# A graph layer with 120,000 edges: edge blocks of 128 in place of 256, and two of eight scalings of a group on ACT

## What was changed

An edge block is 128 edges, one unit, so a sum takes one gathered unit and one matmul in place of two. There are 938 blocks and 967 pairs, padded to 968, in 32 groups of 8, 29 x 32, 20 and 12. In each full group ACT scales quads 6 and 7, in four halves over the slots 4 to 7 of its period; DVE scales the other six. The table of pairs has twice the entries and is made in two halves. The order of DVE's period stays: `add(a, 4, ...)`, now four additions, comes after `chain_maxima`.

```diff
-BLK = 2
+BLK = 1
 EBLOCKS = -(-N_EDGES // (BLK * UNIT))
 PAIRS = EBLOCKS + TILES - 1
-GB = 16
+GB = 32
 GU = GB * BLK
-SIZES = [4] + [GB] * ((PAIRS - 18) // GB) + [14]
+SIZES = [8] + [GB] * ((PAIRS + 1 - 40) // GB) + [20, 12]
 QUAD = 4
...
-                def place_pairs():
+                def place_pairs(half):
...
-        ACT_AT = {quad: n + 1 for n, quad in enumerate(ACT_SCALES)}
+        ACT_Q = (6, 7)
+        ACT_AT = {quad: n + 1 + (LAST2 - 1) * len(ACT_Q) for n, quad in enumerate(ACT_SCALES)}
         def by_act(g, j):
-            return isinstance(g, int) and (g, j) in ACT_AT
+            if isinstance(g, int) and (g == 0 or g >= LAST2):
+                return (g, j) in ACT_AT
+            return j in ACT_Q
...
-                each_period(pool, gather_features, GBUFS + 1, GROUPS - 2)
+                each_period(pool, gather_features, GBUFS + 1, GROUPS - 3)
...
-                def scale(g, r, j):
-                    for u in range(j * QUAD, (j + 1) * QUAD):
+                def scale(g, r, j, halves=(0, 1)):
+                    half = QUAD // 2
+                    for u in range(j * QUAD + halves[0] * half, j * QUAD + (halves[-1] + 1) * half):
                         for h in range(HEADS):
                             feat = gath[:, r, u, h * HD:(h + 1) * HD]
                             ins = act.activation(feat, feat, ACT.Copy, scale=gath[:, r, u, D + h:D + h + 1])
-                    ins.then_inc(scaled_act, 1)
+                    if halves[-1] == 1:
+                        ins.then_inc(scaled_act, 1)
...
                             copy(g + 2, s + 2 - SLOTS_Q)
+                        if s >= 4 and (not isinstance(g, int) or 0 < g < LAST2):
+                            if s == 4:
+                                act.wait_ge(exp_ready, g + 1)
+                            scale(g, r, ACT_Q[s // 2 - 2], (s % 2,))
...
                     if by_act(g, j):
-                        pe.wait_ge(scaled_act, ACT_AT[g, j])
+                        pe.wait_ge(scaled_act, act_scaled(g, j))
                     else:
                         pe.wait_ge(scaled, scaled_quads(g, j))
```

More of the change, by code:

```diff
@@ L55 @@
 BASES = [sum(SIZES[:g]) for g in range(GROUPS)]
-assert sum(SIZES) == PAIRS and all(n % 2 == 0 and 0 < n <= GB for n in SIZES)
+assert sum(SIZES) == PAIRS + 1 and all(n % 4 == 0 and 0 < n <= GB for n in SIZES)
 QUAD = 4
+ROW_AT = 32
 BIG = 1.0e38
@@ L133, in pair_numbers @@
     for g in range(GROUPS):
-        n[g, :SIZES[g]] = BASES[g] + np.arange(SIZES[g])
-    return np.broadcast_to(n.reshape(1, GROUPS * GB), (TILES - 1, GROUPS * GB))
+        n[g, :SIZES[g]] = np.minimum(BASES[g] + np.arange(SIZES[g]), PAIRS)
+    return np.broadcast_to(n.reshape(1, GROUPS * GB), (ROW_AT + 1, GROUPS * GB))
 class Chain:
@@ L263, in node_stage @@
         stair = t("stair", [steps, 1])
-        numbers = t("numbers", [steps, GROUPS * GB])
+        numbers = t("numbers", [ROW_AT + 1, GROUPS * GB])
         passed = t("passed", [steps, GROUPS * GB])
-        at_pair = t("at_pair", [P, GROUPS, GB])
-        row = t("row", [1, GROUPS * GB])
+        at_pair = t("at_pair", [P, GROUPS // 2, GB])
+        row = t("row", [ROW_AT + 1, GROUPS // 2 * GB])
         meta = t("meta_n", [P, 2, 3 * UNIT], I32)
@@ L272, in node_stage @@
         psW = ctx.enter_context(nc.psum_tensor("psW", [P, 512], F32))
-        assert GROUPS * GB <= 512
+        PLACE = GROUPS // 2
+        assert 2 * PLACE == GROUPS and PLACE * GB <= 512
         cst_in, attn_in, last_in = sem("cst_in"), sem("attn_in"), sem("last_in")
@@ L290, in node_stage @@
         pairs_ready = sem("pairs_ready")
+        psW_read = sem("psW_read")
         counts_ready, counted, passed_ready, placed = sem("counts_ready"), sem("counted"), sem("passed_ready"), sem("placed")
@@ L373, in _ @@
                         if i + 5 == COLUMNS[0]:
-                            sp.wait_ge(pairs_ready, 1)
+                            sp.wait_ge(pairs_ready, 2)
                         if g >= 2 and part == 0:
@@ L432, in pass_pairs @@
                     step(dve.tensor_tensor(stair[:], psW[0:steps, 0:1], cst[0:steps, C_NUMBER:C_NUMBER + 1], ALU.add))
-                    dve.tensor_scalar(passed[:], numbers[:], stair[:], None, ALU.is_gt).then_inc(passed_ready, 1)
-                def place_pairs():
[L437 to L441, removed]
+                    dve.tensor_scalar(passed[:], numbers[0:steps], stair[:], None, ALU.is_gt).then_inc(passed_ready, 1)
@@ new lines, in place_pairs @@
+                def place_pairs(half):
+                    here = slice(half * PLACE * GB, (half + 1) * PLACE * GB)
+                    groups = slice(half * PLACE, (half + 1) * PLACE)
+                    dve.wait_ge(placed, half + 1)
+                    flat = sb["pair_tile"][:].rearrange("p g b -> p (g b)")[:, here]
+                    dve.tensor_copy(flat, psW[0:1, 0:PLACE * GB])
+                    dve.tensor_tensor(row[ROW_AT:], numbers[ROW_AT:, here], psW[ROW_AT:ROW_AT + 1, 0:PLACE * GB], ALU.subtract)
+                    step(dve.tensor_tensor(at_pair[:], psW[:, 0:PLACE * GB].rearrange("p (g b) -> p g b", b=GB),
+                                           cst[:, C_MASKB:C_MASKB + GB].unsqueeze(1).to_broadcast([P, PLACE, GB]), ALU.mult))
+                    dve.sem_inc(psW_read, 1)
+                    dve.tensor_scalar(sb["pair_row"][:].rearrange("p g b -> p (g b)")[:, here], row[ROW_AT:], float(BLK * HEADS), None,
@@ L442, in place_pairs @@
                                       ALU.mult).then_inc(pairs_ready, 1)
[L443 to L446, removed]
+                    step(dve.tensor_reduce(sb["tile_of"][:, groups], at_pair[:], AX.X, ALU.add))
@@ L448, in rows_of @@
+                    step(dve.tensor_scalar(sb["tile_off"][:, groups], sb["tile_of"][:, groups], -float(P), None, ALU.mult))
                 def rows_of(g):
@@ L520, in _ @@
                     if i == PLAN0 + 1:
-                        place_pairs()
+                        place_pairs(0)
+                    if i == PLAN0 + 3:
+                        place_pairs(1)
                     if i in COLUMNS:
@@ L621, in _ @@
                         pe.wait_ge(passed_ready, 1)
-                        pe.matmul(psW[:, 0:GROUPS * GB], ones[0:steps, :], passed[:], start=True, stop=True).then_inc(placed, 1)
+                        pe.matmul(psW[:, 0:PLACE * GB], ones[0:steps, :], passed[:, 0:PLACE * GB], start=True, stop=True).then_inc(placed, 1)
+                    if i == PLAN0 + 2:
+                        pe.wait_ge(psW_read, 1)
+                        pe.matmul(psW[:, 0:PLACE * GB], ones[0:steps, :], passed[:, PLACE * GB:], start=True, stop=True).then_inc(placed, 1)
 def edge_stage(nc, sb, edges, feats, xb, wr, br):
@@ L743, in edge_stage, with act_scaled @@
         ACT_SCALES = [(LAST2, j) for j in range(3, SIZES[LAST2] // PQ)] + [(LAST, j) for j in range(2, SIZES[LAST] // PQ, 2)]
-        ACT_AT = {quad: n + 1 for n, quad in enumerate(ACT_SCALES)}
+        ACT_Q = (6, 7)
+        ACT_AT = {quad: n + 1 + (LAST2 - 1) * len(ACT_Q) for n, quad in enumerate(ACT_SCALES)}
         def by_act(g, j):
-            return isinstance(g, int) and (g, j) in ACT_AT
+            if isinstance(g, int) and (g == 0 or g >= LAST2):
+                return (g, j) in ACT_AT
+            return j in ACT_Q
+        def act_scaled(g, j):
+            if isinstance(g, int) and g >= LAST2:
+                return ACT_AT[g, j]
+            return g * len(ACT_Q) - (len(ACT_Q) - ACT_Q.index(j) - 1)
         def scaled_quads(g, j):
+            if isinstance(g, int) and g == 0:
+                return j + 1
             if not isinstance(g, int) or g < LAST2:
-                return quads_before(g) + j + 1
-            return quads_before(g) + j + 1 - sum(quad <= (g, j) for quad in ACT_SCALES)
+                return g * (SLOTS_Q - len(ACT_Q)) - (SHORT // PQ - len(ACT_Q) + sum(q <= j for q in ACT_Q) - j - 1)
+            return quads_before(g) + j + 1 - (LAST2 - 1) * len(ACT_Q) - sum(quad <= (g, j) for quad in ACT_SCALES)
         with nc.Block() as block:
@@ L1972, in build @@
             "tile_off": keep("tile_off", [P, GROUPS]),
-            "pair_tile": keep("pair_tile", [1, GROUPS, GB], I32),
-            "pair_row": keep("pair_row", [1, GROUPS, GB], I32),
             "reset": keep("reset", [P, GBUFS, UNIT + 1]),
@@ L1982, in build @@
         }
+        pair_table = keep("pair_table", [ROW_AT + 1, GROUPS, GB], I32)
+        sb["pair_tile"], sb["pair_row"] = pair_table[0:1], pair_table[ROW_AT:]
         node_stage(nc, sb, ins["x"], ins["conv"], ins["conv_t"], ins["attn"], ins["attn_rows"], ins["edges"], ins["numbers"], feats, slots_x,
```

## The computation

```python
feat_all = einsum('ni,rhid->rnhd', layernorm(x), conv_weights)   # node stage
feat_src_e = feat_all[edge_type, edge_src]
e = leaky_relu(el + er)                # el, er: one logit a head, of source and destination
m = segment_max(e, edge_dst)
ex = exp(e - m[edge_dst])
alpha = ex / segment_sum(ex, edge_dst)[edge_dst]
h = segment_sum(alpha[..., None] * feat_src_e, edge_dst) + h_bias
...
x = x + h
x = x + ffn(layernorm(x))              # 8 experts, top 2, hidden 1024
```

## The kernel as it stood

| what | us |
|---|---|
| median of three runs | 2083.51 (2082.49 to 2087.15) |
| the profiled execution, its own time | 2082.85 |
| its span in the profile | 2081.0 |
| PE busy | 1788.6 (86%) |
| DVE busy | 1124.5 (54%) |
| ACT busy | 866.7 (42%) |
| POOL busy | 1143.8 (55%) |
| from 250 to 1500 us, in the edge stage: PE, DVE, ACT, POOL busy of 1250 | 1019.1, 851.8, 610.6, 947.1 |
| granted TensorE clock in that stretch (1 is full speed) | 0.79 |

### One profiled run, no edit

How to read it: one execution, slowest core, us unless ns; L and a number is a source line. 1 busy time by engine, 2 the same in 40 slices (tenths; PEclk the granted TensorE clock), 3 DMA queues, 4 the chain that set the end, 5 groups by cost and what they waited for, 6 DMA issues and landing times. The chain is left out here.

```text
span 2081.0 us, 34365 instructions
## 1 busy us (share of the span) xinstructions
PE 1788.6 (86%) x9138; PEld 1549.5 (74%) x9139; DVE 1124.5 (54%) x3075; ACT 866.7 (42%) x2347; POOL 1143.8 (55%) x1164
## 2 busy tenths in 40 slices
PE   8999877888878888887887888788867999999997
PEld 6888766676766777676676777667657889899886
DVE  6323245767766766776776677677685412112111
ACT  2222453544544444454454445445665422222221
POOL 4100277777777777777777777777614632211222
PEclk9999856877888788887887778788877999999999
DMA  7453344444444444444444444443429887877863
GB/s 252 180 192 148 137 110 110 115 111 109 111 112 110 109 113 111 109 111 113 110 110 113 110 110 112 111 111 106 129 71 330 287 252 247 245 244 248 249 215 92
DMA packets 121155, 315.49 MB, mean 152 GB/s; under 512 B 27047, under 2 KB 71335, under 8 KB 106180
## 3 DMA queue, kind: packets, MB, share of 16 engines
q0 software_dynamic: 60192, 149.24, 27.8%
q1 hardware_dynamic: 60836, 164.88, 23.0%
HBM read 257.36 MB, written 57.71 MB: 151 GB/s over the span
## 5 line engine op out<-in xcount | busy, mean ns | idle before, releaser
L787 POOL DMA_INDIRECT gath<-feats,idxT x996 | 951.9, 956 | 488.9 <-issue 294.7
L1137 PE MATMUL psP<-gath,hot 128*128 128x260 f32 x1992 | 602.8, 455 | 38.5 <-DVE gath L894 38.0
L1137 PEld LDWEIGHTS psP<-gath,hot 128*128 128x128 f32 x1992 | 428.3, 226 | 114.1 <-issue 39.9
L1034 ACT COPY hotT<-psOT 128x512 f32<-128x512 f32 x249 | 144.8, 582 | 442.2 <-PE psOT L1096 441.5
L1024 ACT ACTIVATE hot<-cst,ndlT 128x128 f32<-128x128 f32 x996 | 317.5, 393 | 4.7 <-PEq L325 4.7
L1121 PEld LDWEIGHTS psE<-er,hotT 128*128 128x128 f32 x1992 | 298.8, 228 | 26.6 <-issue 24.2
L1121 PE MATMUL psE<-er,hotT 128*128 x1992 | 295.5, 297 | 16.4 <-DVE er_e L818 16.4
L894 DVE TENSOR_TENSOR gath<-gath,psA 128x1024 f32<-128x1024 f32 x241 | 291.5, 1220 | 10.2 <-ACT gath L1062 2.6
L903 DVE TENSOR_TENSOR acc<-acc,psP 128x260 f32 x498 | 210.9, 424 | 151.3 <-PE psP L1137 60.5
L1479 POOL DMA_INDIRECT out<-acc,node x66 | 103.4, 1567 | 313.9 <-DMA out<-acc,node 165.3
L1663 ACT ACTIVATE acc<-psH,w1buf 128x256 f32<-128x256 f32 (+1 forms) x344 | 122.7, 424 | 333.9 <-PE psH L1554 323.0
(11 more groups left out here) (232 smaller groups left out, 1184.6 us busy)
## 6 DMA issues: line engine op xcount, KB each, us to landing
w1buf<-in_experts SPq DMA_DIRECT2D x43, 1030.0 KB, 8.8
w2buf<-in_experts SPq DMA_DIRECT2D x43, 1024.0 KB, 5.4
feats<-frow SPq DMA_DIRECT2D x29, 1040.0 KB, 3.9
gath<-feats,idxT POOLq DMA_INDIRECT x996
meta<-in_edges SPq DMA_DIRECT2D x464, 12.0 KB
acc<-slots_x SPq DMA_DIRECT2D x23, 258.0 KB, 6.6
gath<-in_b SPq DMA_DIRECT2D x43, 128.0 KB, 6.4
acc<-slots_x SPq DMA_DIRECT2D x20, 129.0 KB, 6.3
```

The costliest lines, as they stand in the source:

```text
L787: pool.indirect_dma_start(gath[:, r, u], None, feats, bass.IndirectOffsetOnAxis(ap=idxT[:, r, u:u + 1], axis=0)).then_inc(gath_in[r], 16)
L1034: act.copy(hotT[:, j % 2], psOT[:]).then_inc(hotT_copied, 1)
L1137: ins = pe.matmul(psP[:, bank(g, b, r), 0:FW], hot[:, r, u], gath[:, r, u], start=u % BLK == 0, stop=u % BLK == BLK - 1)
```

## Measured

The kernel now needs 7.9% more time.

The changed kernel takes 2248.76 us, the median of ten runs (2234.70 to 2263.25), against 2083.08 us before (ten runs, 2080.63 to 2087.15). The ratio is 1.0786, with a 95% interval of 1.0753 to 1.0819: slower by 166 us. The profiled execution took 2254.65 us, its span is 2252.8 us.

A forecast was written before the change was run, and what follows sets the result against it. It took DVE to become the bound in place of POOL's gathers: 1255 us before, 1310 us after (30.25 groups x 43.3), less some 8 us for the last group, so +47 us: 2131 us, range 2068 to 2175.

The forecast's parts named there:

- POOL's gathers set the pace before: Edge stage before the change: 1.26 us a gather, 40.3 us a group of 32; DVE needs about 36.5 us.
- The 28 gathers fewer: Gathers on POOL, 996 to 968: would save 35 us if POOL stayed the bound, giving 2048 us; faster had chance 0.20.
- 30.25 groups: Edge stage after the change: 968 / 32 groups, at 43.3 us each, make 1310 us.
- Sixteen more additions: DVE in the edge stage: 32 additions a group, not 16, at about 0.62 us each, cost about 9.9 us a group.
- Moving two scalings to ACT: Edge stage: takes 2 x 1.21 = 2.4 us a group off DVE; ACT can hold them.
- DVE's 1.7 us of waiting for the chain's input: DVE in the edge stage: about 1 us of this wait a group goes behind the longer additions, leaving 43 us.
- The banks hold one quad and not two: PSUM banks: PE's next quad waits for DVE's additions, also those behind the chain of maxima; 0.3 us a group allowed.
- the 44.0 us of work and waits: DVE's group in the edge stage: 36.5 + 9.9 - 2.4 us, before about 1 us of waiting is taken off.
- 43.3 us a period in sum: Edge stage after the change: DVE's 43 us a group plus 0.3 us for the banks, above POOL's 40.3 us.
- The shorter last group: End of the edge stage: gives back some 8 us, by estimate.
- the forecast's 47: Whole kernel: slower by 47 us, to about 2131 us; slower had chance 0.74.

## Afterwards

### Why the direction was right and the size wrong

The main cause of the outcome is a loss of up to 6.4 us in each period of the edge stage (46.7 us against 40.3 from 1000 us on; 45.3 against 40.2 in the mean of all 31), and about half of it is a standstill between two engines. With one sum for each gathered unit of 128 edges the four PSUM banks hold the sums of one quad (four units) in place of two. PE can then not begin the sixth quad of a group until DVE has added the fifth, which DVE does only behind its chain of maxima, the serial work that follows the maxima of the logits over the group; PE stands 5.4 us, then runs at half clock, and DVE waits 2.9 us for the chain's result, which PE sends back for the next step, the shifts, only after those sums. With only the fifth quad's additions moved ahead of the chain the kernel took 2162.1 us, 87 us less, and 43.2 us a period. The rest of the loss in the periods is the additions themselves: with half of them left out as well, which spoils the output, it took 2087.1 us.

Point by point:

- **POOL's gathers set the pace before, 1.26 us each, and DVE was only 3.8 us a group from being the bound.** Right. After, DVE waits 0.0 us for gathers in the middle of the stage. The 28 gathers fewer gave nothing: each kernel has 32 groups and 31 periods between first and last logits, and once a period is set by DVE and PE it is the periods that count. The forecast multiplied by 30.25 groups; at its own 43.3 us the 31 periods are 1342 us and not 1310.
- **Sixteen more additions cost about 9.9 us of DVE a group.** Nearly right: four in a row start 0.65 us apart (1055.37, 1056.03, 1056.69, 1057.34), 10.4 us for sixteen.
- **Moving two scalings to ACT gives DVE 2.4 us back.** Wrong in this order of the program: with them given back to DVE the kernel took 2241.7 us, the same within the intervals. They filled the time in which DVE now waits for PE. ACT did have room for them, as forecast: its share took 8.1 us a period (80.7 us in ten).
- **Of DVE's 1.7 us of waiting for the chain's input about 1 us goes behind the longer additions.** Only 0.4 us went: 1.3 us a period were left (12.8 us in about ten), against 0.7 in the forecast. In the rows from 1034 to 1174 us DVE waited 2.1 to 2.2 us in the two periods in which PE's sums of the fourth quad ran at half clock (3.8 us for the eight matmuls), and not at all in the third, where they took 2.00 us.
- **The banks hold one quad and not two; 0.3 us allowed for it.** This is the step that failed. The coupling was seen, with the fifth quad named, and then priced as a trifle: the wait that it makes DVE take at the shifts measured 2.9 us a period and not 0.3. The runs close the sum: the 44.0 us of work and waits that the forecast had for DVE, less the 0.4 us, and 2.9 us more are 46.5, against 46.7 measured. With the additions ahead of the chain a period took 3.5 us less; that is the 2.9 us and the 1.3 us of the wait for the chain's input, which these additions then fill, less 0.7 us of another wait. Not all of the 3.5 us is the coupling, then. That it comes from the ring of banks, and does not need the 16 added additions, is shown by the kernel before with two banks in place of four: PE stood up to 5.1 us and DVE waited 1.5 us a period at the shifts, with 16 additions as ever. There it cost only 4 us from first to last logits, as DVE had its slack of 3.8 us a period; in the changed kernel that slack was used up. The two timelines of before could have given the price: PE's products for the shifts stand in its program behind the sixth quad's sums, so the chain "end of the first addition, eight matmuls, two products" had to be laid against DVE's own work from there to the shifts, three more additions, with the scalings gone that used to stand between. By durations of before at full clock, 2.0 us for the eight matmuls and 0.65 us for the two products, that chain is 0.7 us longer than three additions of 0.65 us (an estimate). In the changed kernel it came at half clock: the first addition ended at 1055.79 us, the products at 1060.72 us, and DVE had been done with its additions at 1057.76 us.
- **43.3 us a period in sum.** This is by chance nearly the period without the standstill (43.2 us). From there to POOL's 40.3 us it is the additions: with half of them left out as well a period took 40.5 us and the kernel 2087.1 us.
- **The node stage was left out of the sum.** It takes 13 us more. The record loads wait for both halves of a table whose second half is made two tiles later; with a wait for the first half only, the first logits came at 256.2 us in place of 269.3 us.
- **The shorter last group gives back 8 us.** From the last logits to the last addition it was 1.6 us.

Together: from first to last logits 160 us were lost, where the forecast had 55 (1310 - 1255). Of the 105 us between, 63 are the longer periods, 31 x (45.3 - 43.3), and 42 are the count: 1342 in place of 1310 after, and 1245 in place of 1255 before. With 13 us of the node stage and 6 of the 8 us that were not given back this is 124 us on top of the forecast's 47, or 171 of the 172 us by which the spans of the two profiled executions differ.

The half clock is part of the wait. In the changed kernel the eight matmuls after PE's pause took 3.83 us at a granted clock of 0.50, and 2.00 us at 1.00, and the two products took 1.1 us where they took 0.65 us at full clock in the kernel before; so by estimate up to 2.3 of DVE's 2.9 us come from it. The Trainium skill, TensorE: Matmul & The Clock Gate, "What's actually happening", says that the throttled state is the default and that activity releases it; the trace agrees: 0.50 after the 5.4 us pause, 0.51 still from 1063 to 1069 us, with PE busy throughout, and 1.00 from 1069.2 us. The kernel before has such a pause too, 5.44 us ahead of the logits at 1063 us with a clock of 0.50 behind it, but there nothing in DVE's rows waited at the shifts. How much the time would gain with the pause but at full clock was not tried.

Why not simply more places for the sums? One sum takes 260 of the 512 values that the kernel declares for each bank, so a second does not fit beside it, and the edge stage already holds four other banks besides the four for the sums. A ring with more places was not tried; the order of DVE's instructions was.

The longer turns come late: in the trace of the changed kernel a turn of the loop, three periods, took 135.3 to 137.3 us up to about 890 us and 139.7 to 140.0 us after. What changed is the wait for the chain's input. From 498 to 722 us it was at most 0.2 us in a period; from 909 us on it was 2.0 to 2.2 us in two periods of three, and the mean granted clock in these two fell from between 0.79 and 0.84 to 0.71 and 0.76. Why the clock fell there stays open. The runs of the changed kernel spread over 29 us where those of before spread over 7 us; in the trace of the kernel whose record loads wait for the first half only, all turns but the first, shorter one took 135.5 to 137.4 us, and its 31 periods 19 us less.

### What to carry to other kernels

When a change makes each item in a ring of buffers smaller, count how much work the ring still holds, and look for the place where the consumer has a long serial chain between two of its turns: there the producer can stop, and everything behind the producer in its program order stops with it. An operation moved off a busy engine gains nothing if it stood where that engine would wait: two scalings a group, given back to DVE, left the time at 2241.7 us against 2248.8; and once another engine sets the pace, fewer items for the old one gain nothing while the number of periods stays the same.

### What the runs showed of the hardware

A pause of 5.4 us on PE, inside a stage in which it is over 80% busy, was enough for the granted clock to be 0.50 (1.2 GHz) when it went on; the eight matmul records that followed took 3.83 us in place of 2.00, and the clock stood at 0.50 or 0.51 up to 1069 us, 13 us on, although PE was busy throughout. With the pause shortened by the order of DVE's instructions, the mean granted clock over the whole span was 0.869, against 0.836; in the kernel before it was 0.857. Handing a bank back by a semaphore alone still takes about 0.2 us of DVE's time beside 0.65 us with the addition. Between two stores of the node stage SP's queue took 5.0 us to issue eight loads of edge records, and 1.7 us for four of twice the size.
